# A four-layer graph network on one core: the third layer's input is no longer stored by its encoder; its decoder forms it again from the two halves of the double rows

## The diff under test

The encoder's store of the sum is dropped, with the table `t_x`, its semaphores, and the wait of a load for that store. The decoder loads the double rows `t_xs` in the place of `t_x` and adds their halves on DVE, in place, ahead of the addition of the bias. Its other tiles move to other places in the same large buffer `dense`, since the double rows take more room; each keeps three buffers. The order of the blocks stays from the last to the first.

```diff
-        t_x = dram("t_x", (NR, D))
+        x3s = [xs[i] for i in range(3)]
+        x3r = [t[:, :, XW1:XW1 + D] for t in x3s]
+        x3l = [t[:, :, 0:D] for t in x3s]
+        LO = 3 * K * W2
+        yin3 = [dense[:, LO + i * KD:LO + i * KD + KH].rearrange("p (k f) -> p k f", k=K) for i in range(3)]
+        yown3 = [dense[:, LO + i * KD + KH:LO + (i + 1) * KD].rearrange("p (k f) -> p k f", k=K) for i in range(3)]
+        oa3 = [dense[:, LO + (3 + i) * KD:LO + (4 + i) * KD].rearrange("p (k f) -> p k f", k=K) for i in range(3)]
+        GO = LO + 6 * KD
+        gs3 = [dense[:, GO + i * GROUP * H2:GO + (i + 1) * GROUP * H2].rearrange("p (c f) -> p c f", c=GROUP)
+        TO = GO + SLOTS * GROUP * H2
+        tT3 = [dense[:, TO + i * KH:TO + (i + 1) * KH].rearrange("p (k f) -> p k f", f=D) for i in range(3)]
...
             def enc_load(r, u, p):
                 b = r * SLOTS + u
                 if needed(b - SLOTS + 1):
                     sp.wait_ge(L2["h"].sem, L2["h"].after(b - SLOTS + 1))
-                if needed(r):
-                    sp.sem_inc(tock, 1)
-                    sp.wait_ge(L2["stx"][u].sem, L2["stx"][u].after(r * 16))
                 sp.sem_inc(tock, 1)
                 sp.dma_start(xs[u][0:p], rows_of(t_xs, NB - b, p)).then_inc(L2["ld"][u].sem, 16)
-
-            def enc_store_x(r, u, p):
-                b = r * SLOTS + u
-                sp.wait_ge(L2["join"].sem, L2["join"].after(b + 1))
-                sp.sem_inc(tock, 1)
-                sp.dma_start(rows_of(t_x, NB - b, p), x2[u][0:p]).then_inc(L2["stx"][u].sem, 16)
...
-            node_loop_back(sp, (enc_load, 0), (enc_store_x, 1), (enc_store, 6), (enc_sums, 1))
+            node_loop_back(sp, (enc_load, 0), (enc_store, 6), (enc_sums, 1))
             stored(sp, L2, 16)
-            for u in range(SLOTS):
-                sp.wait_ge(L2["stx"][u].sem, L2["stx"][u].after(16 * len(range(u, NB + 1, SLOTS))))
...
             def dec_load(r, u, p):
...
-                sp.dma_start(xin[u][0:p], rows_of(t_x, NB - b, p)).then_inc(L3["ld"][u].sem, 16)
+                sp.dma_start(x3s[u][0:p], rows_of(t_xs, NB - b, p)).then_inc(L3["ld"][u].sem, 16)
...
             def dec_bias(r, u, p):
                 v.wait_ge(L3["ld"][u].sem, L3["ld"][u].after(r * 16 + 16))
-                nc.vector.tensor_tensor(xin[u][0:p], xin[u][0:p], bd2b[0:p, :].rearrange("p (a f) -> p a f", a=1)
+                nc.vector.tensor_tensor(x3r[u][0:p], x3r[u][0:p], x3l[u][0:p], ALU.add).then_inc(L3["join"].sem, 1)
+                v.wait_ge(L3["join"].sem, L3["join"].after(r * SLOTS + u + 1))
+                nc.vector.tensor_tensor(x3r[u][0:p], x3r[u][0:p], bd2b[0:p, :].rearrange("p (a f) -> p a f", a=1)
                                         .to_broadcast([p, K, D]), ALU.add).then_inc(L3["xb"].sem, 1)
```

More of the change, by code:

```diff
@@ L310, in gnn @@
         KD = K * D
+        KH = K * H2
         dense = sb("dense", [P, 15 * KD])
@@ L317, in gnn @@
         oa = [area(6 + i) for i in range(3)]
-        yin = [dense[:, (3 + i) * KD:(3 + i) * KD + K * H2].rearrange("p (k f) -> p k f", k=K) for i in range(3)]
         hb = [sb(f"hb{i}", [P, K, XW1]) for i in range(3)]
@@ L402, in gnn @@
         need = sb("need", [1, NB + 1], I32)
-        gs3 = [dense[:, 9 * KD + i * GROUP * H2:9 * KD + (i + 1) * GROUP * H2].rearrange("p (c f) -> p c f", c=GROUP)
-               for i in range(SLOTS)]
         gs2 = [t.rearrange("p k c f -> p (k c) f")[:, 0:GROUP, :] for t in (g, tot)] \
@@ L407, in gnn @@
         below = dense[0:1, 0:(NB + 1) * NGROUP].rearrange("p (b g) -> p b g", b=NB + 1)
-        yown = [dense[:, (3 + i) * KD + K * H2:(4 + i) * KD].rearrange("p (k f) -> p k f", k=K) for i in range(3)]
+        x3s = [xs[i] for i in range(3)]
[7 more added lines that the diff above has]
+        gs3 = [dense[:, GO + i * GROUP * H2:GO + (i + 1) * GROUP * H2].rearrange("p (c f) -> p c f", c=GROUP)
+               for i in range(SLOTS)]
+        TO = GO + SLOTS * GROUP * H2
+        tT3 = [dense[:, TO + i * KH:TO + (i + 1) * KH].rearrange("p (k f) -> p k f", f=D) for i in range(3)]
+        assert TO + 3 * KH <= 15 * KD
         heads = dense[:, 0:RING * 2 * D].rearrange("p (k c f) -> p k c f", k=RING, c=2)
@@ L457, in gnn @@
         L2 = phase("node", NB + 1, LN + "nb join h sc2 dz scal tr trc mm relu mm2 y",
-                   {"ld": slots(16), "lda": slots(16), "sto": slots(16), "stx": slots(16)})
+                   {"ld": slots(16), "lda": slots(16), "sto": slots(16)})
         E3 = phase("edge", NPAIR, "ring", GP)
@@ L462, in gnn @@
         G3 = phase("late", NGROUP, "index written3", GL)
-        L3 = phase("node", NB + 1, "sc own scal tr trc d1 d1c d2 xb x3",
+        L3 = phase("node", NB + 1, "join sc own scal tr trc d1 d1c d2 xb x3",
                    {"ld": slots(16), "lda": slots(32), "sto": slots(16)})
@@ L997, in dec_sums @@
                     sp.sem_inc(tock, 1)
-                sp.dma_start(yown[u][0:p], rows_of(t_y, NB - b, p)).then_inc(L3["lda"][u].sem, 16)
+                sp.dma_start(yown3[u][0:p], rows_of(t_y, NB - b, p)).then_inc(L3["lda"][u].sem, 16)
                 groups = sp.value_load(need[0:1, bass.ds(b, 1)], min_val=1, max_val=NGROUP)
@@ L1001, in dec_sums @@
                 sp.sem_inc(tock, 1)
-                sp.dma_start(yin[u][0:p], rows_of(t_yacc, NB - b, p)).then_inc(L3["lda"][u].sem, 16)
+                sp.dma_start(yin3[u][0:p], rows_of(t_yacc, NB - b, p)).then_inc(L3["lda"][u].sem, 16)
             def dec_load(r, u, p):
@@ L1014, in dec_store @@
                 sp.sem_inc(tock, 1)
-                sp.dma_start(rows_of(out, NB - b, p), oa[u][0:p]).then_inc(L3["sto"][u].sem, 16)
+                sp.dma_start(rows_of(out, NB - b, p), oa3[u][0:p]).then_inc(L3["sto"][u].sem, 16)
             node_loop_back(sp, (dec_store, 4), (dec_load, 1), (dec_sums, 0))
@@ L1569, in dec_scale @@
                 v.wait_ge(L3["lda"][u].sem, L3["lda"][u].after(r * 32 + 32))
-                nc.vector.tensor_tensor(yin[u][0:p], yin[u][0:p], yown[u][0:p], ALU.add).then_inc(L3["own"].sem, 1)
+                nc.vector.tensor_tensor(yin3[u][0:p], yin3[u][0:p], yown3[u][0:p], ALU.add).then_inc(L3["own"].sem, 1)
                 v.wait_ge(L3["sc"].sem, L3["sc"].after(b + 1))
                 v.wait_ge(L3["own"].sem, L3["own"].after(b + 1))
-                nc.vector.tensor_tensor(yin[u][0:p], yin[u][0:p], dz[0:p, u, :].rearrange("p (k a) -> p k a", a=1)
+                nc.vector.tensor_tensor(yin3[u][0:p], yin3[u][0:p], dz[0:p, u, :].rearrange("p (k a) -> p k a", a=1)
                                         .to_broadcast([p, K, H2]), ALU.mult).then_inc(L3["scal"].sem, 1)
@@ L1588, in dec_x3 @@
                 for h in range(2):
-                    nc.vector.tensor_tensor(oa[u][0:p, h:8:2, :], dec_view[0:p, 4 * h:4 * h + 4, :],
-                                            xin[u][0:p, h:8:2, :], ALU.add)
-                nc.vector.tensor_tensor(oa[u][0:p, 8:K, :], dec_view[0:p, 8:K, :], xin[u][0:p, 8:K, :], ALU.add) \
+                    nc.vector.tensor_tensor(oa3[u][0:p, h:8:2, :], dec_view[0:p, 4 * h:4 * h + 4, :],
+                                            x3r[u][0:p, h:8:2, :], ALU.add)
+                nc.vector.tensor_tensor(oa3[u][0:p, 8:K, :], dec_view[0:p, 8:K, :], x3r[u][0:p, 8:K, :], ALU.add) \
                     .then_inc(L3["x3"].sem, 1)
@@ L1804, in dec_turn @@
                 for j in range(K // 2):
-                    i = nc.tensor.transpose(ps[:, j * P:j * P + p], yin[u][0:p, 2 * j:2 * j + 2, :]
+                    i = nc.tensor.transpose(ps[:, j * P:j * P + p], yin3[u][0:p, 2 * j:2 * j + 2, :]
                                             .rearrange("p k f -> p (k f)"), ident[0:p, 0:p])
@@ L1816, in dec_hidden @@
                         o = 4 * h if lo == 0 else 8 + h
-                        i = nc.tensor.matmul(hid_view[:, o:o + hi - lo, 0:p], wd1s[:, h, :], tT[u][:, lo:hi, 0:p],
+                        i = nc.tensor.matmul(hid_view[:, o:o + hi - lo, 0:p], wd1s[:, h, :], tT3[u][:, lo:hi, 0:p],
                                              start=True, stop=True)
@@ L1964, in dec_first @@
                 b = r * SLOTS + u
-                turned(L3["trc"], b, p, tT[u], K // 2, L3["tr"], L3["d1"], ACT.Relu, be2c[:, :])
+                turned(L3["trc"], b, p, tT3[u], K // 2, L3["tr"], L3["d1"], ACT.Relu, be2c[:, :])
             def dec_z3(r, u, p):
```

## The computation

```python
h = jnp.maximum(_layernorm(x, axis=-1), 0.0)
x = x + _L2_gnn_ref(h, edge_index, ...)

# _L2_gnn_ref, with gcn_conv = D^-1/2 (A+I) D^-1/2 (x @ W) + b
z = relu(gcn_conv(x, edge_index, W_enc1, b_enc1, n))      # 128 -> 128
z = relu(gcn_conv(z, edge_index, W_enc2, b_enc2, n))      # 128 -> 64
z = relu(z @ W_dec1 + b_dec1)                             # 64 -> 128
x_hat = z @ W_dec2 + b_dec2                               # 128 -> 128
```

## Baseline

| | us |
|---|---|
| time before, median of 3 runs (8582.44 to 8639.55) | 8620.49 |
| the profiled execution, its own time | 8627.66 |
| span of the profiled execution | 8626.0 |
| DVE busy | 5256.2 (61%) |
| POOL (GpSimd) busy | 4965.8 (58%) |
| PE busy | 3610.4 (42%) |
| ACT busy | 2813.7 (33%) |
| encoder: stores of `t_x` issued | 4546.3 to 5430.6 |
| decoder: loads of `t_x` issued | 6060.4 to 6682.1 |

### One profiled run, no edit

The page is one execution under the profiler, slowest core; times in us unless marked ns, Lnnn a source line. Parts: engine busy times, 40 slices in busy tenths (PEclk is TensorE's granted clock), DMA queues, the critical chain, the costliest instruction groups (busy, mean ns, idle before and its releaser), DMA issues. The chain is left out here.

```text
span 8626.0 us, 108882 instructions
## 1 busy us (share of the span) xinstructions
PE 3610.4 (42%) x16871; PEld 2679.6 (31%) x16871; DVE 5256.2 (61%) x22591; ACT 2813.7 (33%) x6849; POOL 4965.8 (58%) x4624
## 2 busy tenths in 40 slices
PE   7103555555666777760004666200784322223000
PEld 1002333335565666650003445200563211111000
DVE  8766555557997777767885657322663444444544
ACT  0671000004762333324554546100231333333122
POOL 0005888884446666665556770466777555555566
PEclk9555666667888998985556778655997555555555
DMA  8894222226882222226668989311895222222333
GB/s 228 313 360 123 41 41 41 41 41 196 275 258 75 77 78 77 77 74 158 159 159 292 331 282 308 104 46 45 297 327 178 87 80 81 79 82 79 99 117 105
DMA packets 1124317, 1274.72 MB, mean 148 GB/s; under 512 B 220879, under 2 KB 933433, under 8 KB 1113734
## 3 DMA queue, kind: packets, MB, share of 16 engines
q1 hardware_dynamic: 924340, 976.28, 35.1%
q0 software_dynamic: 199904, 297.70, 14.5%
HBM read 680.81 MB, written 620.27 MB: 151 GB/s over the span
## 5 line engine op out<-in xcount | busy, mean ns | idle before, releaser
L651 POOL DMA_INDIRECT dense<-t_xs,gidx x784 | 776.0, 990 | 611.0 <-issue 288.7
L1743 PE MATMUL ps<-dense,w 128*128 128x256 f32 x3136 | 818.3, 420 | 238.9 <-DVE dense L1461 190.5
L479 POOL DMA_INDIRECT g<-t_src,gidx x398 | 405.9, 1020 | 774.6 <-DVE keyr L513 653.5
L1743 PEld LDWEIGHTS ps<-dense,w 128*128 128x128 f32 x3136 | 646.7, 212 | 372.8 <-DVE dense L1461 188.6
L497 POOL DMA_INDIRECT t_acc<-tot,sidx x392 | 640.9, 1635 | 141.8 <-issue 124.6
L790 ACT ACTIVATE dense<-dense,nbi,sc 128x128 f32<-128x128 f32 (+1 forms) x1580 | 624.7, 480 | 233.8 <-DVE nbi L1404 167.7
L651 POOL DMA_INDIRECT dense<-t_y,gidx x392 | 374.5, 955 | 476.2 <-DVE gidx L1554 352.3
L1112 POOL DMA_INDIRECT g<-out_rows,gidx x392 | 371.2, 947 | 417.6 <-DVE didx L1600 312.1
L1461 DVE SCALAR_TENSOR_TENSOR dense<-xT 128x256 f32<-128x256 f32 x1568 | 543.6, 419 | 29.2 <-issue 15.9
L556 PE MATMUL ps<-ident,keyr 128*128 128x128 f32 x394 | 118.7, 399 | 1056.2 <-DVE seq L526 585.0
L589 POOL DMA_INDIRECT out_rows<-dense,sidx x392 | 387.1, 988 | 262.4 <-DVE dense L1649 136.6
(11 more groups left out here) (311 smaller groups left out, 12102.1 us busy)
## 6 DMA issues: line engine op xcount, KB each, us to landing
dense<-t_xs SPq DMA_DIRECT2D x78, 1320.0 KB
dense<-in_x SPq DMA_DIRECT2D x156, 640.0 KB
t_xs<-dense SPq DMA_DIRECT2D x98, 528.0 KB, 7.3
t_xs<-hb SPq DMA_DIRECT2D x78, 660.0 KB
t_sum<-dense SPq DMA_DIRECT2D x98, 512.0 KB
t_src<-dense SPq DMA_DIRECT2D x78, 640.0 KB
t_acc<-dense SPq DMA_DIRECT2D x78, 640.0 KB
dense<-t_acc SPq DMA_DIRECT2D x78, 640.0 KB
```

The costliest lines, as they stand in the source:

```text
L479: gp.indirect_dma_start(rows[:, p.k, c, :], None, table, bass.IndirectOffsetOnAxis(ap=gidx[:, p.k, c:c + 1], axis=0)) \
L651: gp.indirect_dma_start(rows[:, p.k, c, :], None, table, bass.IndirectOffsetOnAxis(ap=gidx[:, p.k, c:c + 1], axis=0)) \
L1743: i = nc.tensor.matmul(ps[:, o:o + 2 * P], w1[:, k, :], xm[:, p.w, k, :], start=(k == 0), stop=(k == R - 1))
```

## Forecast, written ahead of the run

Both stages were taken as bound by DMA, except the decoder's last stretch, which waits for GpSimd's late scatters. 8620 - 137 (encoder) + 70 (decoder) = 8553 us, range 8465 to 8640.

## Timing with the edit

Slower: a run takes 0.51% more time than it did.

| | before | after |
|---|---|---|
| time, median of 42 runs each, us | 8604.99 | 8656.39 |
| ratio after / before, 95% interval | | 1.0051 (1.0034 to 1.0067) |
| the profiled execution, its own time, us | 8627.66 | 8630.23 |
| encoder phase, from its first late scatter to the first gather of the next phase, us | 916.5 | 835.6 |
| decoder phase, from its first late scatter to the first gather `dense<-out_rows` of the next phase, us | 656.6 | 731.8 |

The kernel became slower by half a per cent, about 44 us by the ratio, where 67 us less was forecast. The encoder became 81 us shorter, and the decoder 75 us longer.

A forecast was written before the change was run, and what follows sets the result against it.

The forecast's parts named there:

- The encoder is bound by DMA, nine tenths of the dropped bytes' time is gained: Encoder: DMA share 0.96; dropping a 51.2 MB store frees 152 us of DMA time, nine tenths gained, 137 us.
- The late scatters go on as before, and the added loads fill the tail behind them: Decoder: added bytes stretch the front while scatters run on, filling the tail; about 710 us against 640, losing 70.
- The addition on DVE fits into idle time and costs nothing: Decoder: the new join on DVE, 1.49 us a block or 118 us in all, fits DVE's idle time, costing nothing.

## Afterwards

### Why the prediction was wrong

The prediction was 8553 us, a gain of 67 us: 137 us gained in the encoder, which no longer stores 51.2 MB, and 70 us lost in the decoder, which reads 54.4 MB more. The median came to 8656 us after 8605 us before, a ratio of 1.0051 (1.0034 to 1.0067).

**The main cause of the loss: the decoder ends when GpSimd's late scatters end, and the change made those slower.** The scatters lasted 630 us before and 700 to 705 us in four profiles with the new decoder, and the decoder phase went from 657 us to between 727 and 732 us. The new decoder alone, with the old encoder, gave the loss by itself: 1.0058 (1.0025 to 1.0091). The encoder gained too little against it, about 50 us.

**"The encoder is bound by DMA, nine tenths of the dropped bytes' time is gained": wrong.** This is the step that cost the gain: 137 us were forecast, and about 50 us came. Behind the late scatters, the share of busy DMA fell from 0.93 to 0.68 with the store dropped, and the time of a block only from 9.6 or 9.7 us (two profiles) to between 9.3 and 9.5 us (five). DMA was busy nearly all the time before, but its rate did not set the pace there. The blocks waited for one load, which SP issued late, since in its queue the load stood behind a wait for the y (the encoder's output) of an earlier block. In the kernel before, SP stood 289 us in 58 such waits in the encoder (total us, times, longest):

```profile
SPq L978 <- DVE dense L1546: 288.8, 58, 13.9
```

When in the changed kernel that wait was moved one block back, a block took 8.1 us behind the scatters, DVE's waits for the load were gone there, and the kernel was 1.6% faster than before (0.9841, 0.9782 to 0.9900). That the join's idle time ended with a DMA had been read as a lack of DMA rate; it was the moment of issue. Two limits remain: the later store was not tried with the old encoder, and beside the scatters, where most of the 50 us were gained, fewer bytes did help. Why they did is open.

**What the encoder gained was also hidden by waits that differ from run to run.** While the late scatters run, DVE sometimes stops ahead of y for up to 33 us, and no record shows what ends it. These waits made 37 to 120 us of the encoder in five profiles with the new encoder, whose phase took 836 to 925 us. With them taken off, the phase takes 785 to 806 us in those five, and 843 and 849 us in the two profiles with the old encoder. So the dropped store is worth about 50 us, by an estimate that takes such waits as independent of it. In time, the dropped store with the old decoder could not be told from nothing: 1.0018 (0.9973 to 1.0063).

**"The late scatters go on as before, and the added loads fill the tail behind them": wrong, though the size of the loss, 70 us, came out nearly right (71 to 75).** That was luck. The rate of the decoder's front had been put at 338 GB/s and was 370, so the front grew less than was reckoned. But the scatters grew by 70 to 75 us, and so the tail stayed: SP still waited 123 us for them, after 130 us before. Two errors cancelled in one number. In its program GpSimd's loop of scatters waits only for its own loads, indices and scatters, not for the other engines, so it was slowed by what ran beside it.

**"The addition on DVE fits into idle time and costs nothing": wrong by about 20 us.** With the double rows loaded and no addition, the scatters took 683 us and the decoder 710 us, and with both 700 to 705 and 727 to 732 us. With the addition and loads as short as before, it was 666 and 692 us. The bytes make GpSimd wait until its scatters have landed (86 us in all, after 12). The addition makes each scatter longer (1239 ns on average, after 1177; 1216 ns or more in all five profiles with it, 1177 ns or less in the three without). DVE had time to spare, but GpSimd's scatters, which set the end, ran beside it.

On the first of these two costs the Trainium skill, page "DMA: Bandwidth & Descriptors", section "Queues, rings and completion order", says that every DMA engine takes turns between the queues it serves, a whole packet at a time. The waits for landing, 12 us before and 79 us after, agree with that: the load's rows now lie together as 10 x 1056 bytes in a partition instead of 10 x 512, and in the decoder's front 6914 of 40138 packets in the trace (6060 to 6480 us) have 8 KB or more, where it was 1 of 40313 (6120 to 6480 us). On the second, the Trainium skill, page "SBUF — State Buffer", section "Who interferes with whom", says that a DVE instruction with two SBUF inputs contends with a GpSimd instruction that reads SBUF. The addition is such an instruction, and the trace's 1239 ns after 1177 agrees. The same section of the Trainium skill infers that a `tensor_tensor` does not stall the descriptors that GpSimd makes. Here the phase of scatters was 35 us longer with one added and the bytes as before, so the measurement decides for this case. That the two mechanisms are the ones at work was not shown by itself; the runs show which part of the change brings which wait.

**What stays open.** In the two profiles of the changed kernel the phases sum to about +2 and +7 us, while the medians say +51 and +28. Both profiled executions were faster than the median of their runs, by 26 and 10 us, and the profile before with which they are compared was 23 us slower than its own. That the rest lies in the encoder's irregular waits is likely, since no other phase varied so much, but no slower execution was profiled. What ends those waits stays open too.

### What to carry to other kernels

A DMA share near 1 (0.93 here) does not by itself say that a stage is bound by DMA: look at when the load is issued that the next engine waits for, and what stands ahead of it in its queue. Where a stage ends with a stream of small scatters, do not take added loads as hidden in the tail: here they slowed the very scatters that the tail waits for, from 630 to 683 us, so price them by the scatters. Work put into an engine's idle time need not be free either when it runs beside GpSimd's scatters: here the addition on DVE cost about 20 us.

### What the runs showed of the hardware that was not expected

- With the loads of double rows, the DMA of the decoder's front ran at 370 to 377 GB/s in all, at a DMA share of 0.97 to 0.99; with the loads of 512-byte rows it had reached 338 to 347 at 0.96. So in this kernel the rate at a nearly full share was not one constant.
- While GpSimd scattered, DVE stood still for up to 34.5 us (in the kernel with the later store of y), while DMA moved only 144 GB/s and GpSimd went on with its scatters. A stretch of 60 us in the kernel without the addition shows DVE busy for 10 us, DMA at a share of 0.45 and GpSimd with 54 instructions (columns: PE, its weight loads, DVE, ACT and GpSimd, then PE clock, DMA share, GB/s):

```profile
4980.00:5040.00 60.00, 15.46 (x49) 10.44 (x49) 10.11 (x39) 9.92 (x18) 47.03 (x54) 0.53 0.45 150
```

- The phase of edges ahead of the encoder took 1997 to 2004 us in the four profiles from one chip and 1947 to 1954 us in the four others, with the same code there.
